# RWKV-style decoder layer on 8 cores: split first loads, attention of the own tokens by token block, fillers dropped

**Profile.** One profiled execution on the slowest core, in us unless ns is written; L12 is line 12 of the kernel. 1 busy time (PEld: TensorE's weight loads), 2 busy tenths in 40 slices (PEclk: granted clock), 3 DMA queues, 4 the chain that ended last, 5 costly groups with the idle time before them and its releaser, 6 DMA issues.

```text
span 134.5 us, 2174 instructions; the slowest of 8 cores (131.4 to 134.5 us)
## 1 busy us (share of the span) xinstructions
PE 121.6 (90%) x696; PEld 101.6 (76%) x696; DVE 102.7 (76%) x241; ACT 97.3 (72%) x193; POOL 28.2 (21%) x42
## 2 busy tenths in 40 slices
PE   5949999999999999999999999977799999999910
PEld 5949888888888883459974564965789999989800
DVE  3569598999999999999717649858676867778540
ACT  3029949989899799998599869876585885874300
POOL 2027339927303500000590200101001000000000
PEclk9986999999999999999999999999999999999995
DMA  3699999958999997998999520000000000001011
GB/s 111 108 280 305 374 249 342 326 213 285 365 366 426 308 412 235 380 318 307 375 389 381 200 74 0 0 0 0 5 0 0 2 5 0 0 0 66 12 40 50
DMA packets 8973, 24.58 MB, mean 183 GB/s; under 512 B 1024, under 2 KB 2048, under 8 KB 8960
## 3 DMA queue, kind: packets, MB, share of 16 engines
q1 hardware_dynamic: 8960, 24.41, 52.9%
HBM read 15.24 MB, written 0.52 MB: 117 GB/s over the span
## 4 chain that ended last, share of the span: by engine, by line
DVE 37%; PE 35%; issue 10%; ACT 8%; DMA 3%; POOL 2%; DVEq 1%; SPq 0%; POOLq 0%
PE bank L575 14%; PE dacc L584 8%; DVE t_states L947 4%; DVE t_states L1008 3%; DVE t_slots L942 3%; DVE t_stats L865 3%; DVE t_slots L841 3%; DMA t_xres<-in_x 3%; DVE t_slots L912 3%; PE bank L535 3%; PE dacc L476 2%; POOL t_rstd L407 2%; DVE t_mixv L834 2%; PE bank L454 2%; DVE t_states L933 2%
## 5 line engine op out<-in xcount | busy, mean ns | idle before, releaser
L407 POOL TENSOR_TENSOR t_rstd<-t_veps,t_minus_half 128x2 f32<-128x2 f32 (+1 forms) x9 | 5.9, 657 | 60.0 <-DVE t_veps L877 60.0
L476 PEld LDWEIGHTS dacc<-t_ident 128*128 128x128 f32 x106 | 15.4, 229 | 3.0 <-POOL t_minus_half L383 1.5
L476 PE MATMUL dacc<-t_ident 128*128 128x128 f32 x106 | 15.8, 314 | 1.5 <-POOL t_minus_half L383 1.5
L535 PE MATMUL bank<-t_wo,t_mixk 128*128 128x512 f32 x32 | 14.4, 597 | 0.6 <-DVE t_mixk L976 0.6
L575 PE MATMUL bank<-t_z,t_gate 128*128 128x256 f32 x80 | 12.9, 283 | 1.5 <-DVE t_z L1037 1.5
L464 PE MATMUL bank<-t_mixv,t_wv 128*128 128x256 f32 x64 | 14.1, 379 | 0.0
L464 PE MATMUL bank<-t_mixk,t_wk 128*128 128x256 f32 x64 | 14.1, 379 | 0.0
L464 PEld LDWEIGHTS bank<-t_mixv,t_wv 128*128 128x128 f32 x64 | 12.1, 190 | 1.6
L464 PEld LDWEIGHTS bank<-t_mixk,t_wk 128*128 128x128 f32 x64 | 12.1, 190 | 1.6
L575 PEld LDWEIGHTS bank<-t_z,t_gate 128*128 128x128 f32 x80 | 11.1, 188 | 2.1 <-issue 1.7
L575 PE MATMUL bank<-t_z,t_up 128*128 128x256 f32 x80 | 12.6, 279 | 0.0
(11 more groups left out here) (147 smaller groups left out, 264.2 us busy)
## 6 DMA issues: line engine op xcount, KB each, us to landing
t_stage<-in_gate_t SPq DMA_DIRECT2D x4, 704.0 KB, 8.2
t_gate<-t_stage SPq DMA_DIRECT2D x4, 704.0 KB, 5.6
t_stage<-in_up_t SPq DMA_DIRECT2D x4, 704.0 KB, 6.2
t_up<-t_stage SPq DMA_DIRECT2D x4, 704.0 KB, 6.4
t_stage<-in_down_t SPq DMA_DIRECT2D x3, 768.0 KB, 6.9
t_down<-t_stage SPq DMA_DIRECT2D x3, 768.0 KB, 6.1
t_xres<-in_x SPq DMA_DIRECT2D x4, 256.0 KB, 7.9
t_wk<-in_wk_t SPq DMA_DIRECT2D x1, 1024.0 KB, 8.6
```

Of the source, the lines that this page charges most:

```text
L407: pool.tensor_tensor(rstd[b][:, ts], veps[b][:, ts], minus_half[:, ts], ALU.pow).then_inc(done["pow"], 1)
L476: pe.matmul(dacc[0][:, 0:P], ident[:, :], ident[:, :], start=True, stop=True).then_inc(done["warm"], 1)
L535: last = pe.matmul(bank_of(b, "res3_", n)[:, :], tanh_r[b][:, k, n * P:(n + 1) * P], wo[:, k, :], start=False, stop=(k == C - 1))
```

**Timings so far.**

- time, median of 3: 136.4 us (135.87 to 136.59)
- profiled execution, its time: 136.28 us
- its span, slowest core (core 2): 134.5 us; all cores 131.4 to 134.5 us
- granted TensorE clock, mean of core 2: 0.977 of full
- PE busy: 121.6 us (90%), x696
- DVE busy: 102.7 us (76%), x241
- ACT busy: 97.3 us (72%), x193
- POOL busy: 28.2 us (21%), x42
- chain that ended last: DVE 37%, PE 35%, issue 10%, ACT 8%, DMA 3%
- fillers (L476), PE busy: 15.8 us, x106 records (two for each product)

**Reference program.**

```python
x = x + attn(layernorm(x))                # k, v, r = shifted mixes @ Wk, Wv, Wr (512 x 512)
                                          # wkv: a recurrence over tokens, per channel:
                                          #   q = max(p, k+u); out = (e^(p-q) a + e^(k+u-q) v) / (e^(p-q) b + e^(k+u-q))
                                          #   p' = max(p + neg_ew, k); a, b decayed and added to
                                          # attn = (sigmoid(r) * layernorm(wkv)) @ Wo
x = x + wkv2(w, u, layernorm(x), ctx)     # the same recurrence, keys = layernorm(x), values = ctx
x = x + ffn(layernorm(x))                 # silu(x @ gate * gs) * (x @ up * us) @ down * ds, inner width 1408
```

**Change tried.**

- The loads of the first rows of x, wk, wv and so on stay on one queue; the second block of x, the vectors and `role` are issued by ScalarE, on another. wk comes as four row blocks with a semaphore each, and the first projection of PREFIX goes by row block (k outside, the two output groups inside).
- The first layer norm of PREFIX is done by token block. The first channel group of the transposed z has its own copy, share and mix semaphores.
- OWN's first attention goes by blocks of 128 tokens with all four channel groups: `k`, `v`, `pmax`, `gap`, `args`, `den`, `nv`, `num`, `part`, `sq`, `fin`, `return`, `rwa`. The carry from PREFIX, and from block 0 to block 1, goes through new steps `ainit` and `pkeep`. `wkvrows0.1` becomes `rows0.1` and `rows1.1`, and the second norm of OWN is by block as well.
- The exponent's argument that ScalarE made with Relu (`above`) is made by VectorE in `args`, in both chunks. `sharek` reads the copy in SBUF instead of PSUM.
- The `warm` steps end at warm19; those from 20 to 52 are gone. The orders of all four engines are new. Some buffers are placed elsewhere (`own_shift`, `xdecay`, `own_rows`, `own_wkv_rows`, `fade`).

```diff
     PE_STEPS = steps("""
...
-        warm12.0 warm13.0 zin0.0 zin1.0 warm14.0 warm15.0 warm16.0 warm17.0 warm18.0 warm19.0 warm20.0
-        warm21.0 warm22.0 k0.0 k1.0 v0.0 v1.0 zin1.1 zin0.1 r1.0 r0.0 k0.1 k1.1 wkvrows0.0 v0.1 v1.1
-        return0.0 return1.0 res3_0.0 res3_1.0 wo0.0 wo1.0 r1.1 wkvrows0.1 r0.1 return1.1 return0.1 keys0.0
-        keys1.0 res3_0.1 warm23.0 warm24.0 wo0.1 base1.1 base0.1 warm25.0 warm26.0 warm27.0 warm28.0
-        warm29.0 keys0.1 res3_1.1 wo1.1 res4_0.1 warm30.0 warm31.0 warm32.0 warm33.0 warm34.0 warm35.0
-        warm36.0 warm37.0 warm38.0 warm39.0 warm40.0 warm41.0 warm42.0 warm43.0 warm44.0 y0.1 keys1.1
-        flag0.1 warm45.0 warm46.0 warm47.0 warm48.0 warm49.0 warm50.0 warm51.0 warm52.0 zffn0.1 up0.1 up3.1
...
+        warm12.0 warm13.0 zin0.0 zin1.0 warm14.0 warm15.0 warm16.0 warm17.0 warm18.0 warm19.0 k0.0 k1.0 v0.0
+        v1.0 zin1.1 zin0.1 r1.0 r0.0 k0.1 wkvrows0.0 k1.1 v0.1 return1.0 return0.0 r0.1 res3_1.0 wo1.0
+        res3_0.0 wo0.0 rows0.1 v1.1 return0.1 res3_0.1 keys0.0 keys1.0 base0.1 wo0.1 rows1.1
+        keys0.1 r1.1 return1.1 base1.1 res4_0.1 res3_1.1 wo1.1 y0.1 flag0.1 keys1.1 zffn0.1 up0.1 up3.1 up2.1 up6.1 up1.1 up7.1 up4.1 res4_1.1 y1.1
...
     DVE_STEPS = steps("""
...
-        mixv1.1 carry1.0 stat4.0 stat5.0 pinit1.1 aggr2.0 args0.1 veps2.0 pmax1.1 nmr2.0 gap1.1 den0.1 nv0.1
-        args1.1 num0.1 rw0.0 part0.1 rw1.0 nv1.1 den1.1 num1.1 part1.1 sq0.1 stat7.0 sq1.1 fin0.1 fin1.1
...
-        weighmax0.1 aggr8.1 general0.1 veps8.1 xin1.1 nmr8.1 xscan1.1 zlow0.1 xpart1.1 xsq1.1 sum3.1 sum0.1
...
+        ainit0.1 args0.1 pmax1.1 den0.1 rw0.0 nv0.1 rw1.0 num0.1 gap1.1 part0.1 args1.1 sq0.1 fin0.1 stat7.0
+        stat6.0 stat4.1 aggr4.1 aggr3.0 veps4.1 ainit1.1 veps3.0 nmr4.1 nmr3.0 den1.1 nv1.1 xfront0.0 rw0.1
+        num1.1 xfront1.0 part1.1 xin0.0 stat6.1 aggr6.1 xkeep0.0 veps6.1 sq1.1 nmr6.1 fin1.1 xin1.0 stat5.1
...
+        zlow0.1 xscan1.1 xpart1.1 sum2.1 sum3.1 sum0.1 sum6.1 xsq1.1 xfin1.1 prod0.1 sum4.1 sum1.1 sum7.1
...
-            load_x(PREFIX)
-            sp.dma_start(vecs[:, :, :], vecs_in.rearrange("p (n c) -> p n c", c=C)).then_inc(vec_in, 16)
-            sp.dma_start(role[:, :], role_in).then_inc(role_here, 16)
-            load_w("wk", wk, wk_t)
+            sp.dma_start(xres[PREFIX][:, 0, :], x[PREFIX, :, :][0:P, :]).then_inc(x_in[PREFIX][0], 16)
+            for k in range(C):
+                sp.dma_start(wk[:, k, :], wk_t[k * P:(k + 1) * P, :]).then_inc(wk_in[k], 16)
             load_w("wv", wv, wv_t)
...
+            def project_by_rows(b, s, w, p, src):
+
+                need_drained(pe, b, s, p)
+                for k in range(C):
+                    pe.wait_ge(wk_in[k], 16)
+                    if k == 0:
+                        pe.wait_ge(first_mix, 1)
+                    else:
+                        after(pe, "mix" + s, k // 2, b)
+                    for j in range(2):
+                        c = 2 * p + j
+                        last = pe.matmul(paired(b, s, p)[:, j, :], w[:, k, c * P:(c + 1) * P], src[:, k, :],
+                                         start=(k == 0 and j == 0), stop=(k == C - 1 and j == 1))
+                last.then_inc(done[s], 1)
...
-                    if name == "r" and b == OWN:
+                    if b == OWN:
...
                         for c in range(C):
                             for k in range(C):
-                                last = pe.matmul(block_bank("r", n)[:, c, :], wr[:, k, c * P:(c + 1) * P], mixr[b][:, k, own_block(n)],
+                                last = pe.matmul(block_bank(name, n)[:, c, :], w[:, k, c * P:(c + 1) * P], src[b][:, k, own_block(n)],
                                                  start=(k == 0), stop=(k == C - 1))
...
+                elif name == "rows":
+
+                    need_drained(pe, b, "wkvrows", n)
+                    after(pe, "fin", n, b)
+                    for c in range(C):
+                        last = pe.transpose(bank_of(b, "wkvrows", n)[:, c * P:(c + 1) * P], z_columns(b, n)[:, c, :], ident[:, :])
+                    last.then_inc(done[name], 1)
...
+            act.dma_start(xres[PREFIX][:, 1, :], x[PREFIX, :, :][P:T, :]).then_inc(x_in[PREFIX][1], 16)
+            act.dma_start(vecs[:, :, :], vecs_in.rearrange("p (n c) -> p n c", c=C)).then_inc(vec_in, 16)
+            act.dma_start(role[:, :], role_in).then_inc(role_here, 16)
             table(EXP_SET)
...
+                elif name == "ainit":
...
+                    if n:
+                        after(dve, "den", n - 1, b)
+                        after(dve, "num", n - 1, b)
+                    dve.memset(own_fade[:, n, :, 0:1], 0.0)
+                    dve.tensor_copy(xslots[:, n, 0::2, :, 0], xstates[:, n - 1, :, :, P] if n else sum_carry[:, :, :]).then_inc(done["ainit"], 1)
...
                 elif name == "args":
                     after(dve, "gap", n, b)
-                    for j in range(2):
-                        c = 2 * n + j
-                        last = dve.tensor_scalar(fade[n][:, j, now], slot[n][:, 2, j, now], ew[:, c:c + 1], None, ALU.min)
+                    if b == OWN:
+                        for p in range(PAIRS):
+                            after(dve, "num", p, PREFIX)
+                    for j, c in enumerate(chunks_of(b, n)):
+                        dve.tensor_scalar(fade_of(b, n)[:, j, tokens], slot_of(b, n)[:, 2, j, tokens], ew[:, c:c + 1], None, ALU.min)
+                        last = dve.tensor_scalar(slot_of(b, n)[:, 1, j, tokens], slot_of(b, n)[:, 2, j, tokens], vecs[:, FIRST, c:c + 1], -NEW_CAP,
+                                                 ALU.subtract, ALU.max)
                     last.then_inc(done["args"], 1)
```

More of the change, by code:

```diff
@@ L170, in decoder_layer @@
         slot = [slots[:, :, 2 * p:2 * p + 2, :] for p in range(PAIRS)]
-        fade = [sb(f"fade{p}", 2, T + 1) for p in range(PAIRS)]
+        fade_flat = sb("fade", TB * C * (P + 1))
+        fade = [fade_flat[:, p * 2 * (T + 1):(p + 1) * 2 * (T + 1)].rearrange("p (j t) -> p j t", j=2) for p in range(PAIRS)]
+        own_fade = fade_flat[:, :].rearrange("p (n c t) -> p n c t", n=TB, c=C)
         states = states_flat[:, 0:2 * C * (T + 1)].rearrange("p (a c t) -> p a c t", a=2, c=C)
@@ L213, in decoder_layer @@
         ctx_in = [sem(f"ctx_in{b}") for b in range(CHUNKS)]
-        w_in = {n: sem(f"{n}_in") for n in ("wr", "wk", "wv", "wo")}
+        w_in = {n: sem(f"{n}_in") for n in ("wr", "wv", "wo")}
+        wk_in = [sem(f"wk_in{k}") for k in range(C)]
         staged = [sem(f"staged{n}") for n in range(N_WEIGH)]
@@ L231, in bank_uses @@
                 return [("wkvrows", t) for t in range(TB)]
+            if kind(s) == "rows":
+                return [("wkvrows", number(s))]
             return []
@@ L312, in block_bank, with chunks_of, width, slot_of @@
             return bank_of(OWN, s, t)[:, :].rearrange("p (c t) -> p c t", c=C)
+        def chunks_of(b, n):
+            return range(2 * n, 2 * n + 2) if b == PREFIX else range(C)
+        def width(b):
+            return T if b == PREFIX else P
+        def slot_of(b, n):
+            return slot[n] if b == PREFIX else xslots[:, n, :, :, :]
+        def fade_of(b, n):
+            return fade[n] if b == PREFIX else own_fade[:, n, :, :]
+        def states_of(b, n):
+            return st[n] if b == PREFIX else xstates[:, n, :, :, :]
+        def projected(b, s, n):
+            return paired(b, s, n) if b == PREFIX else block_bank(s, n)
+        def z_columns(b, n):
+            return zt[b][:, pair(n), 1:T + 1] if b == PREFIX else zt[b][:, :, 1 + n * P:1 + (n + 1) * P]
+        def rows_free(eng, norm, b, t):
+            if b == OWN and norm == 2:
+                after(eng, "res3_", t, PREFIX)
+            elif b == OWN and norm == 3:
+                for p in range(PAIRS):
+                    after(eng, "keys", p, PREFIX)
         def xslot(k, t):
@@ L325, in normed @@
         def normed(n, b):
-            return wkv_rows[b] if n == 2 else own_rows if by_block(n, b) and n == 3 else z[b]
+            if b == OWN and by_block(n, b) and n < 4:
+                return own_wkv_rows if n == 2 else own_rows
+            return wkv_rows[b] if n == 2 else z[b]
         block = ctx.enter_context(nc.Block())
@@ L478, in step @@
                     norm = TURNS[name]
-                    if by_block(norm, b):
+                    if b == OWN and by_block(norm, b):
                         turn, m = turn_step(norm, b, n)
                         after(pe, turn, m, b)
-                        if name == "zffn":
+                        if name != "keys":
                             need_drained(pe, b, name, n)
@@ L623, in step @@
                 name, n = kind(s), number(s)
-                now = slice(1, T + 1)
+                now, tokens = slice(1, T + 1), slice(1, width(b) + 1)
                 if name == "vecexp":
@@ L637, in step @@
                     after(act, "nmr", n, b)
```

(73 more changed lines are left out.)

192 lines of the change are left out of this document (116 added, 76 removed).

**Forecast.** Ahead of the feed-forward start, a chain through DVE, ACT and PE was taken to bound the kernel. Gains of 4.7 + 1.0 + 0.7 less 1.0 made 5.4 us, so 136.4 - 5.4 = 131.0 us, range 127.5 to 135.0 us.

**Outcome.** Change in run time: +4.7%.

| | before | after |
|---|---|---|
| time, median of 10 | 136.33 us (135.02 to 136.77) | 142.28 us (141.50 to 144.00) |
| after / before | | 1.0471, 95% interval 1.0415 to 1.0527 |
| profiled execution: time, span of its slowest core | 136.28, 134.5 us | 142.88, 141.1 us |
| granted TensorE clock, mean of each core | 0.976 to 0.999 | 0.926 to 0.951 |
| PE / DVE / ACT busy on the slowest core | 121.6 / 102.7 / 97.3 us | 119.8 / 106.5 / 93.7 us |

The kernel became slower by 5.95 us.

What follows compares the result with a forecast made beforehand.

Steps and rivals of the forecast that it cites:

- PE runs without gaps from the feed-forward start to the end, so its start sets the time.: Feed-forward part, starting at 94.98 us: PE runs without gaps from there, so the time is set by when it starts.
- At the start 0.7 us are gained: fewer fillers, and the projection begins on the first row block.: Kernel start: six of nine fillers (2.92 us) remain and the first projection begins on wk's first row block; gain 0.7 us.
- With no fillers the clock may fall, which gives 139 us.: PE gaps, 60 to 90 us: half clock slows output projections and first feed-forward products, adding about 8 us; slower given 0.14.
- the sum: Total gain before the feed-forward start: 4.7 + 1.0 + 0.7 - 1.0 = 5.4 us, taken from 136.4 us.
- the rival: PE's clock falling to half between 60 and 90 us: about 8 us on top of 131.0; slower given 0.14.
- Half of VectorE's waits, 4.7 us, are gained by attention in token blocks.: DVE, 62 to 90 us: block 0 leaves attention earlier, block 1's attention fills about half of 9.4 us waiting; gain 4.7 us.
- the narrower work: Attention chain: a second instruction per group in args and narrower products and scans of 128 tokens; estimated cost 1 us.
- The scan of block 1 held up `zlow0`, the step that the feed-forward part waits for; moved behind it, it gives 1 us.: Ahead of the feed-forward start: block 1's 2.22 us scan stood right before zlow0; now behind it, counted as 1 us gained.
- Block 1 arrives in time.: Feed-forward part: block 1 should still arrive in time, since ten units of block 0 come ahead of it.

**Why the prediction was wrong.**

The forecast was 131.0 us (127.5 to 135.0) with a chance of 0.80 for faster; measured were 142.28 us, against 136.33 before, a ratio of 1.0471 (1.0415 to 1.0527). The main cause is twofold, and each half was taken back on the chip by itself. First, the small vectors (`vecs`, and `role` of 1.5 KB) now come late and hold up the first layer norm; with both put back on the first queue ahead of wk, the changed kernel took 137.60 us. Second, without filler products PE's granted clock falls ahead of the feed-forward part; with 17 fillers put back it took 137.43 us. With both it took 134.08 and 134.48 us, 0.9895 (0.9817 to 0.9974) of the kernel before. The two overlap by 1.6 us (4.7 and 4.9 us singly, 8.0 together): on six of eight cores the clock at the feed-forward start also held with the early vectors alone.

**"PE runs without gaps from the feed-forward start to the end, so its start sets the time."** This held as a frame, but the length was taken as fixed. The start moved from 93.87 to 98.24 us (medians of the cores), and the length from 33.43 to 35.26 us, because the first products ran at the lower clock. The first four product records of 128x256 on core 2 took 1.20 us at the new start, 0.71 us at the old. The cores tell it too: on the two whose clock was 1.00 from 95 to 102 us the length was 33.7 and 33.8 us, on the six at 0.51 to 0.63 it was 35.1 to 35.6 us.

**"At the start 0.7 us are gained: fewer fillers, and the projection begins on the first row block."** This is the step that failed most. The first projection moved from 11.54 to 15.48 us. Which load an engine waits for next was not asked of the diff. `role`, issued at 1.65 us on the second queue while 1 MB of wk went out on the first, took 6.7 to 8.3 us to land instead of 2.5 to 3.9. The new lists put the constants that need it ahead of the norm, in VectorE's list and in ScalarE's. Both facts stood in the diff: `veps13.0 vecs0.0 nmr12.0` and `vecexp0.0 bnorm12.0`. The Trainium skill, on the page "DMA: Bandwidth & Descriptors", section "Issuing engines are not separate DMA queues", says that issuing from several engines saves only the time of issue. The runs fit this: with the new loads alone the kernel before became 1.0136 (1.0051 to 1.0221) times as long, and putting the vectors first on the second queue only made the second block of x late instead (6.9 us), at 138.88 and 138.84 us with the fillers in. Moving the norm ahead in VectorE's list alone gave nothing (138.36 and 138.25 us); moving it ahead in both lists, with the loads left late, brought 136.06 and 137.52 us. Nor were the 0.7 us to be had once the vectors were early: the first projection then began at 11.42 us (median), against 11.54 before.

**"With no fillers the clock may fall, which gives 139 us."** The mechanism was named, but as a rival with a chance of 0.14, and it was left out of the sum. Its place and its size were off: the two output projections of the own tokens kept the full clock (3.67 us each on core 2; before, 3.67 and 3.60), and the loss lay in the steps ahead of the feed-forward part and in its first products. With the vectors early and the fillers still out the kernel took 137.60 us, 3.3 us above the one with both repairs, where the rival had 8. Taking the later 30 fillers out of the kernel before, and nothing else, gave 1.0355 (1.0267 to 1.0443), 4.8 us; the two of its four executions in which no core stood near a clock of 0.89 give 3.9 us. The late start set off the same effect a second time: on core 2 PE stood for 4.66 us ahead of the first transposes, the granted clock was 0.59 from 9 to 13 us and 0.50 from 13 to 16 us (before, 0.60 behind a wait of 1.89 us, and then 1.00), and the transposes took 1.97 us (before 1.79), against 1.09 us with the vectors early. The gap and its price were both to be had from the trace before: with a mean clock of 0.80 from 9 to 17 us behind that wait in view, the removal of fillers of 7.4 us on core 2 between 70 and 93 us should have been a term of the sum.

**"Half of VectorE's waits, 4.7 us, are gained by attention in token blocks."** The mechanism was there and the size was off. With late vectors and clock repaired, the stretch from the first projection to the feed-forward start is 80.50 instead of 82.08 us: 1.6 us for all that was changed in between, where the sum had 4.7 (4.7 for the waits, 1.0 for the scan, less 1.0 for the narrower work, which no run measured alone). On core 2 the attention output that block 0 needs was ready 45.6 us behind the first projection (55.86 + 0.69 - 10.93) instead of 49.7 (61.61 + 1.29 - 13.19), 4.1 us earlier. PE's timeline of that repaired kernel shows where it went:

```profile
54.80 3.60 PE L608 MATMUL bank<-t_wo,t_mixk 128*128 128x512 f32 x8
58.23 0.60 PE L599 MATMUL bank<-t_ident,t_zt 128*128 128x128 f32 x4
...
65.80 3.67 PE L608 MATMUL bank<-t_wo,t_mixk 128*128 128x512 f32 x8
69.31 2.84 PE L536 MATMUL dacc<-t_ident 128*128 128x128 f32 x24
73.14 0.63 PE L599 MATMUL bank<-t_ident,t_zt 128*128 128x128 f32 x4 [0.99 <-DVE t_zt L916]
73.61 1.06 PE L551 MATMUL bank<-t_ident,t_z 128*128 128x128 f32 x8
```

The output was ready at 56.55 us, but PE was still in the other chunk's output projection until 58.2, and the chain of block 0 began 1.7 us behind its input (before, 0.1 us). Later block 1's transposes (at 73.14, waiting for block 1's attention) stand ahead of block 0's keys (at 73.61), whose input from ScalarE was ready at 73.17, 0.4 us earlier. On this core 1.4 of the 4.1 us reached the feed-forward start (80.35 instead of 81.79 us): 0.8 us were gone by block 0's output projection, 1.2 more by its keys and 0.7 more by the feed-forward start. Before, PE was busy in 62 to 71 us for 8.81 of 9 us, so VectorE's free time there was not time that could be gained: PE's in-order list was the tighter limit. These two places in PE's list explain only a part of the 2.7 us, as read from the trace; no run reordered them, and the rest stays open.

**"The scan of block 1 held up `zlow0`, the step that the feed-forward part waits for; moved behind it, it gives 1 us."** It gave nothing. From the start of the last transposes to the feed-forward start it was 2.18 us before on core 2 (92.80 to 94.98) and 2.34 us in the repaired kernel (88.94 to 91.28), though the scan is out of the way. The chain that ended last names the scan, but ScalarE's copy, which `zlow0` needs as well, ended at nearly the same time. ScalarE's and VectorE's timelines of the kernel before, core 2:

```profile
93.49 0.60 ACT L741 ACTIVATE t_z<-bank 128x512 fp32r<-128x512 f32 x1
91.90 2.35 DVE L1008 TENSOR_TENSOR_SCAN t_states<-t_wv,t_slots 128x516 f32<-128x516 f32 x2
94.17 0.67 DVE L1037 TENSOR_TENSOR t_z<-bank,t_z 128x512 fp32r<-128x512 f32 x1
```

The copy ended at 94.09 us and the subtraction began at 94.17 us, so the scan held it up by 0.1 us at most.

**"Block 1 arrives in time."** It did: from 100 to 120 us PE was busy for 19.9 us on core 2, as well in the changed kernel as in the one with both repairs.

**What to carry to other kernels.**

Small loads that start the first chain belong on the queue and ahead of the bulk loads, and every engine's in-order list is to be searched for a step that waits for them ahead of one that does not: here two lists had such a step, and opening one gave nothing. Filler products are a part of the schedule: before they are removed, price the clock in each gap that they filled, and in the dense stretch behind it (3.9 to 4.8 us here for 30 products). Free time of one engine is a gain only up to the next engine whose list is full: of 4.1 us of earlier attention on one core, 1.4 us reached the feed-forward part.

**What the runs showed of the hardware.**

- A load of 1.5 KB on the second queue, beside 1 MB on the first, took 6.7 to 8.3 us to land (the changed kernel); on the first queue ahead of that 1 MB it took 2.5 to 3.9 us in the kernel before and 3.1 to 4.4 us in the changed kernel. Put first on the second queue it took 3.8 to 4.4 us, and the 256 KB behind it 6.3 to 7.7 us instead of 3.3 to 5.9.
- In the changed kernel the 256 KB of x on the second queue took 3.3 to 3.5 us to land on cores 0, 2, 4 and 6, and 5.1 to 5.9 us on cores 1, 3, 5 and 7. Why the cores of a pair differ was not tested.
- PE's granted clock was 0.59 (9 to 13 us) and 0.50 (13 to 16 us) behind a standstill of 4.66 us in the changed kernel, core 2. In the kernel before without its later fillers, core 2, it was 0.79 in 82 to 90 us (PE busy for 3.91 us), 0.80 in 90 to 95 us (busy for 1.23 us) and 0.50 in 94 to 98 us.
- Cores with nearly the same gaps differ. In the changed kernel PE was busy from 92 to 96 us for 2.33 us on core 2 and for 2.30 us on core 4; from 96 to 100 us the clock was 0.50 on core 2 and 1.00 on core 4. Why was not tested.
